# Edges scattered in units of 16 instead of 4, and blocks padded to one tile instead of a pair of tiles

### What does this kernel compute?

```python
q = (X @ Wq)[src]
k = (X @ Wk)[dst]
e = jnp.tanh(q + k)
scores = e @ Wphi
scores = scores - jnp.max(scores)
exp_scores = jnp.exp(scores)
denom = jax.ops.segment_sum(exp_scores, src, num_segments=N)
alpha = exp_scores / (denom[src] + 1e-09)
vy = (X @ Wy_w + Wy_b)[dst]
ve = e @ We
msg = alpha[:, None] * (vy + ve)
out = jax.ops.segment_sum(msg, src, num_segments=N)
...
x = _layernorm(x + out, axis=-1)
```

### Which lines change?

The unit of the scatter grows from 4 to 16 records, the group shrinks from 60 to 52 tiles (62 groups), and the chunk within a group grows from 20 to 28 tiles. There are then 4 scatters per group. Offsets count records instead of units, so a unit may begin at any record: each run is rounded up to whole units in the group, the part past its end is written too, and what the next group writes there covers it. So each group's scatters wait until those of the group before have landed. Unused units go to a stretch behind the list instead of being dropped by a bounds check. A block is padded to a multiple of 128 edges (with 15 records of room for the last unit) instead of 256. The two tiles of a pair can therefore belong to different blocks: TensorE writes two sums side by side and VectorE adds each to its block. The loop's branches ask for chunks of 16 tiles, and the lag is flushed in a tail of 6 steps in which no new pair starts. The constant `row1c` is made between fences 3 and 4 instead of at the start.

```diff
-UNIT = 4
+UNIT = 16
-SORT_CHUNK = 20
+SORT_CHUNK = 28
...
     TPG = min(NT, (PARTS * COLS - NB * (UNIT - 1)) // PARTS // PB * PB)
     NG = -(-NT // TPG)
...
-    max_units = (E + NG * NB * (UNIT - 1)) // UNIT
-    max_pairs = (max_units + NB * (UNITS_PER_PAIR - 1)) // UNITS_PER_PAIR
-    NP = -(-max_pairs // PAIRS_PER_CHUNK) * PAIRS_PER_CHUNK
+    GAP = UNIT - 1 + PARTS - 1
+    max_tiles = (E + NB * GAP) // PARTS
+    NP = -(-max_tiles // CHUNK) * PAIRS_PER_CHUNK
...
-    slist = nc.dram_tensor("sorted_list", (LU, UNIT), i32).ap()
+    slist = nc.dram_tensor("sorted_list", (LIST + PARTS * COLS, 1), i32).ap()
...
@@ tensor_plan
             for g in range(NG):
                 e.matmul(COLB[0:NE, g:g + 1], starts[0:1, g, :], ones[0:1, 0:1], start=True, stop=True)
-                made = e.matmul(COLB[0:NB, NG + g:NG + g + 1], units[0:1, g, :], ones[0:1, 0:1], start=True, stop=True)
+                made = e.matmul(COLB[0:NB, NG + g:NG + g + 1], counts[0:TPG, g, 0:NB], ones[0:TPG, 0:1], start=True, stop=True)
...
+            e.matmul(TOTROW[:, 0:NB], cupto[0:NB, NG - 1:NG].to_broadcast([NB, PARTS]), identf[0:NB, 0:NB], start=True, stop=True).then_inc(row_totals, 1)
@@ vector_plan
-            line.did(e.tensor_reduce(tot, units[:, :, :].rearrange("p g b -> p b g"), AX.X, ALU.add))
...
+            line.did(e.tensor_scalar(toti2, TOTROW[:, 0:NB], float(GAP), None, ALU.add))
...
@@ gpsimd_sort
             for g in range(NG):
                 e.wait_ge(group_merged, g + 1)
+                if g:
+                    e.wait_ge(units_moved, 16 * UNITS_PER_ROW * g)
                 for j in range(UNITS_PER_ROW):
                     o = g * UNITS_PER_ROW + j
                     e.indirect_dma_start(slist, bass.IndirectOffsetOnAxis(ap=dest[:, o:o + 1].bitcast(u32), axis=0),
-                                         sortd[:, g, j * UNIT:(j + 1) * UNIT], None, bounds_check=LU - 1, oob_is_err=False).then_inc(units_moved, 16)
+                                         sortd[:, g, j * UNIT:(j + 1) * UNIT], None).then_inc(units_moved, 16)
...
@@ in_parts
-        sure_pairs = -(-E // (PAIR * PARTS))
-        FIRST_ASKED = min(NC, -(-sure_pairs // PAIRS_PER_CHUNK) + 1)
+        SURE = min(NC, -(-NT // CHUNK))
...
+            def more(c):
+                end = c * PAIRS_PER_CHUNK
...
+                with e.If(used_tiles > c * CHUNK):
+                    part_of_pass(end, end + PAIRS_PER_CHUNK, end + PAIRS_PER_CHUNK)
+                    more(c + 1)
+                with e.Else():
+                    part_of_pass(end, end + TAIL, end)
...
@@ tensor_steps
                     for j in range(PAIR):
-                        made = e.matmul(SM[p % 2][:, 0:SUMS], ohw[:, p % 3, j, :], slot[:, r, j, A:SLOT], start=j == 0, stop=j == PAIR - 1)
+                        made = e.matmul(SM[p % 2][:, j * SUMS:(j + 1) * SUMS], ohw[:, p % 3, j, :], slot[:, r, j, A:SLOT], start=True, stop=True)
                     made.then_inc(totalled, 1)
@@ vector_steps
-                    else:
-                        e.wait_ge(accumulated, p)
-                    e.tensor_tensor(sums[:, bass.ds(b, SUMS)], sums[:, bass.ds(b, SUMS)], SM[p % 2][:, 0:SUMS], ALU.add).then_inc(accumulated, 1)
+                    for j in range(PAIR):
+                        t = p * PAIR + j
+                        b = e.snap(regs[t % CHUNK], min_val=0, max_val=(NB - 1) * SUMS)
+                        if t:
+                            e.wait_ge(accumulated, t)
+                        e.tensor_tensor(sums[:, bass.ds(b, SUMS)], sums[:, bass.ds(b, SUMS)], SM[p % 2][:, j * SUMS:(j + 1) * SUMS],
+                                        ALU.add).then_inc(accumulated, 1)
```

More of the change, by code:

```diff
@@ L57, in gnn_program @@
     g_tiles = [min(TPG, NT - g * TPG) for g in range(NG)]
-    max_units = (E + NG * NB * (UNIT - 1)) // UNIT
-    max_pairs = (max_units + NB * (UNITS_PER_PAIR - 1)) // UNITS_PER_PAIR
-    NP = -(-max_pairs // PAIRS_PER_CHUNK) * PAIRS_PER_CHUNK
+    GAP = UNIT - 1 + PARTS - 1
+    max_tiles = (E + NB * GAP) // PARTS
+    NP = -(-max_tiles // CHUNK) * PAIRS_PER_CHUNK
     NTS = NP * PAIR
-    LU = NTS * UNITS_PER_TILE
-    MAPC = 16
-    assert NP <= PARTS * MAPC and N + 1 < 1 << 14 and NB * (UNIT - 1) < PARTS * COLS // 2
+    LIST = NTS * PARTS
+    MAPC = 32
+    assert NTS <= PARTS * MAPC and N + 1 < 1 << 14 and NB * (UNIT - 1) < PARTS * COLS // 2
     NBL = 8
@@ L77, in gnn_program @@
     QUADS = SORT_CHUNK // PB
-    UNIT_BITS, UPP_BITS = UNIT.bit_length() - 1, UNITS_PER_PAIR.bit_length() - 1
-    assert UNIT == 1 << UNIT_BITS and UNITS_PER_PAIR == 1 << UPP_BITS
+    UNIT_BITS, TILE_BITS = UNIT.bit_length() - 1, PARTS.bit_length() - 1
+    assert UNIT == 1 << UNIT_BITS and PARTS == 1 << TILE_BITS
     table = nc.dram_tensor("table", (N + 1, ROW), f32).ap()
-    slist = nc.dram_tensor("sorted_list", (LU, UNIT), i32).ap()
+    slist = nc.dram_tensor("sorted_list", (LIST + PARTS * COLS, 1), i32).ap()
     ctx = ExitStack()
@@ L134, in gnn_program @@
         sortd = sb(sort, "sorted_groups", [PARTS, NG, COLS], i32)
-        counts = sb(sort, "tile_block_counts", [PARTS, NG, NBH * NBL], bf16)
+        dest = sb(sort, "unit_destinations", [PARTS, NG * UNITS_PER_ROW], i32)
+        base = sb(sort, "base_parts", [PARTS, 2, NG, NB], bf16)
+        counted = ExitStack()
+        counts = sb(counted, "tile_block_counts", [PARTS, NG, NBH * NBL], bf16)
         srcs = sb(early, "src_edges", [PARTS, NT], i32)
@@ L148, in gnn_program @@
         rest = sb(early, "q_rest", [PARTS, 2, GB, A], f32)
-        ZU = max(z for z in range(1, 65) if LU // PARTS % z == 0)
-        zeros = sb(early, "zero_units", [PARTS, ZU * UNIT], i32)
+        ZU = max(z for z in range(1, 129) if LIST // PARTS % z == 0)
+        zeros = sb(early, "zero_records", [PARTS, ZU], i32)
         tmp = sortd[:, :, :].rearrange("p g e -> p (g e)")[:, 0:NT]
@@ L421, in gnn_program @@
         early.close()
-        dest = sb(sort, "unit_destinations", [PARTS, NG * UNITS_PER_ROW], i32)
-        base = sb(sort, "base_parts", [PARTS, 2, NG, NB], bf16)
         plan = ExitStack()
-        units = sb(plan, "run_units", [PARTS, NG, NB], f16)
         starts = sb(plan, "run_starts", [PARTS, NG, NB + 1], f16)
@@ L430, in gnn_program @@
         unit_row = sb(plan, "unit_number_row", [PARTS, UPG], f16)
-        unit_no = sb(plan, "unit_number", [PARTS, UNITS_PER_ROW], f32)
+        unit_no = sb(plan, "unit_first_place", [PARTS, UNITS_PER_ROW], f32)
         ge = sb(plan, "unit_at_or_past_start", [PARTS, 2, UPG], f16)
-        map_ge = sb(plan, "pair_past_block", [PARTS, MAPC, NB], bf16)
+        map_ge = sb(plan, "tile_past_block", [PARTS, MAPC, NB], bf16)
         stepi = sb(plan, "steps_int", [PARTS, 3, NG], i32)
@@ L436, in gnn_program @@
         destf = sb(plan, "unit_destinations_f32", [PARTS, NG * UNITS_PER_ROW], f32)
-        pair_no = sb(plan, "pair_number", [PARTS, MAPC], f32)
-        bmf = sb(plan, "pair_block", [PARTS, MAPC], f32)
+        tile_no = sb(plan, "tile_number", [PARTS, MAPC], f32)
+        bmf = sb(plan, "tile_block", [PARTS, MAPC], f32)
         minus = sb(plan, "minus_the_one_before", [PARTS, PARTS], f32)
-        rowp = sb(plan, "row_block_pairs", [PARTS, 3, NB], f32)
+        rowp = sb(plan, "row_block_tiles", [PARTS, 2, NB], f32)
         colf = sb(plan, "col_starts_units", [PARTS, 6, NG], f32)
-        colp = sb(plan, "col_block_pairs", [PARTS, 4], f32)
-        colpi = sb(plan, "col_block_pairs_int", [PARTS, 1], i32)
-        colph = sb(plan, "col_block_pairs_f16", [PARTS, 1], f16)
+        colp = sb(plan, "col_block_tiles", [PARTS, 4], f32)
+        colpi = sb(plan, "col_block_tiles_int", [PARTS, 1], i32)
+        beforef = sb(plan, "before_f32", [PARTS, PARTS], f32)
         TOTS, BASES = [bank[6], bank[0]], [bank[7], bank[1]]
-        COLB, TOT, BASE = bank[4], bank[6], bank[7]
+        COLB, TOTROW, TOT, BASE = bank[4], bank[5], bank[6], bank[7]
         GH = 512 // (2 * UNITS_PER_ROW)
@@ L494, in tensor_plan @@
                 e.matmul(COLB[0:NE, g:g + 1], starts[0:1, g, :], ones[0:1, 0:1], start=True, stop=True)
-                made = e.matmul(COLB[0:NB, NG + g:NG + g + 1], units[0:1, g, :], ones[0:1, 0:1], start=True, stop=True)
+                made = e.matmul(COLB[0:NB, NG + g:NG + g + 1], counts[0:TPG, g, 0:NB], ones[0:TPG, 0:1], start=True, stop=True)
             made.then_inc(cols_turned, 1)
-            e.wait_ge(pairs_f16, 1)
-            e.matmul(BASE[0:NB, 0:1], before[0:NB, 0:NB], colph[0:NB, :], start=True, stop=True).then_inc(pairs_before, 1)
+            e.wait_ge(col_tiles_made, 1)
+            e.matmul(BASE[0:NB, 0:1], beforef[0:NB, 0:NB], colp[0:NB, 2:3], start=True, stop=True).then_inc(tiles_before, 1)
+            e.matmul(TOTROW[:, 0:NB], cupto[0:NB, NG - 1:NG].to_broadcast([NB, PARTS]), identf[0:NB, 0:NB], start=True, stop=True).then_inc(row_totals, 1)
             e.wait_ge(deltas_made, 1)
@@ L532, in vector_plan @@
```

(78 more changed lines are left out.)

88 lines of the change are left out of this document (37 added, 51 removed).

### Where does the old version spend its time?

The page is one execution under the profiler, slowest core; times in us unless marked ns, Lnnn a source line. Parts: engine busy times, 40 slices in busy tenths (PEclk is TensorE's granted clock), DMA queues, the critical chain, the costliest instruction groups (busy, mean ns, idle before and its releaser), DMA issues. The chain is left out here.

```text
span 6384.0 us, 122932 instructions
## 1 busy us (share of the span) xinstructions
PE 4918.2 (77%) x34109; PEld 3881.7 (61%) x34109; DVE 4060.8 (64%) x11294; ACT 2417.7 (38%) x8769; POOL 4361.1 (68%) x4273
## 2 busy tenths in 40 slices
PE   4969999995037777777777777787777777777776
PEld 4844444443036666666666666666666666666665
DVE  3379999996036666666666665666666665666656
ACT  2417777775013333333333333333333333333333
POOL 1007777777767777777777777777777777777770
PEclk8555555555568888888889898988888888888988
DMA  3100000000012222232223222222222222222234
GB/s 100 37 2 3 3 4 4 3 3 3 2 47 78 77 78 77 76 77 77 76 77 78 77 78 77 77 77 77 77 77 77 77 77 76 77 77 78 78 75 92
DMA packets 269309, 380.58 MB, mean 60 GB/s; under 512 B 105645, under 2 KB 213279, under 8 KB 268415
## 3 DMA queue, kind: packets, MB, share of 16 engines
q0 software_dynamic: 190464, 335.42, 20.8%
q1 hardware_dynamic: 49684, 25.80, 1.4%
q10 hardware_dynamic: 28522, 11.42, 0.7%
HBM read 357.96 MB, written 19.59 MB: 59 GB/s over the span
## 5 line engine op out<-in xcount | busy, mean ns | idle before, releaser
L940 POOL DMA_INDIRECT gathered<-table,dst_rows x3392 | 3313.8, 977 | 1095.7 <-issue 965.8
L984 PE MATMUL bank<-gathered,weighted_onehots 128*128 128x193 f32 x6764 | 1797.5, 395 | 2.0
L969 PE MATMUL bank<-gathered,identity_f 128*128 128x128 f32 x3388 | 952.6, 369 | 926.2 <-DMA gathered<-table,dst_rows 900.7
L790 POOL DMA_INDIRECT sorted_list<-sorted_groups,unit_destinations x864 | 1023.1, 1184 | 476.4 <-issue 476.4
L1028 DVE TENSOR_TENSOR e_times_phi<-gathered,phi 128x128 f32<-128x128 f32 x1693 | 494.9, 292 | 1299.6 <-ACT gathered L999 1294.0
L984 PEld LDWEIGHTS bank<-gathered,weighted_onehots 128*128 128x128 f32 x6764 | 1272.2, 222 | 21.9 <-issue 3.4
L969 PEld LDWEIGHTS bank<-gathered,identity_f 128*128 128x128 f32 x3388 | 613.5, 226 | 1103.3 <-DMA gathered<-table,dst_rows 1099.9
L999 ACT ACTIVATE gathered<-bank 128x128 f32<-128x128 f32 x1694 | 471.0, 278 | 1876.0 <-PE bank L974 1772.8
L994 ACT ACTIVATE src_onehots_T<-bank 128x256 bf16<-128x256 bf16 x1695 | 649.3, 383 | 1109.3 <-PE bank L959 1104.7
L1050 DVE TENSOR_SCALAR weighted_onehots<-row_to,src_in_block_f,edge_weight 128x128 f32<-128x128 f32 x3384 | 1031.7, 355 | 2.8
L974 PE MATMUL bank<-q_parts,src_onehots_T 128*128 x10164 | 1025.6, 210 | 6.6
(11 more groups left out here) (174 smaller groups left out, 2978.0 us busy)
## 6 DMA issues: line engine op xcount, KB each, us to landing
gathered<-table,dst_rows POOLq DMA_INDIRECT x3392
sorted_list<-sorted_groups,unit_destinations POOLq DMA_INDIRECT x864
table<-in_x ACTq DMA_DIRECT2D x4, 1562.5 KB
x_in<-in_x SPq DMA_DIRECT2D x24, 256.0 KB, 3.0
x_again<-in_x SPq DMA_DIRECT2D x48, 128.0 KB, 2.3
out<-out_rows SPq DMA_DIRECT2D x48, 128.0 KB, 1.9
table<-k_and_q ACTq DMA_DIRECT2D x24, 128.0 KB, 2.0
sorted_list<-zero_units ACTq DMA_DIRECT2D x1, 1776.0 KB, 13.4
```

What stands on the lines that cost most here:

```text
L790: e.indirect_dma_start(slist, bass.IndirectOffsetOnAxis(ap=dest[:, o:o + 1].bitcast(u32), axis=0), sortd[:, g, j * UNIT:(j + 1) * UNIT], N ...
L940: e.indirect_dma_start(slot[:, r, j, 0:ROW], None, table, bass.IndirectOffsetOnAxis(ap=gidx[:, t:t + 1].bitcast(u32), axis=0)).then_inc(ga ...
L969: e.matmul(K[:, 0:PAIR * A], identf[:, :], slot[:, r, :, 0:A], start=True, stop=False)
L984: made = e.matmul(SM[p % 2][:, 0:SUMS], ohw[:, p % 3, j, :], slot[:, r, j, A:SLOT], start=j == 0, stop=j == PAIR - 1)
```

### How fast was the old version?

| | before |
|---|---|
| median of 3 runs | 6395.52 us (6391.07 to 6401.46) |
| the profiled execution | 6385.81 us, span 6384.0 us |
| PE busy | 4918.2 us (77%) |
| DVE busy | 4060.8 us (64%) |
| ACT busy | 2417.7 us (38%) |
| POOL busy | 4361.1 us (68%) |
| scatters (L790) | 864, 1023.1 us busy |
| gathers (L940) | 3392, 3313.8 us busy |

### What was predicted before the run?

VectorE was taken to bound the sort, with GpSimd's scatters trailing, and GpSimd's gathers the tile loop. 240 + 124 + 45 - 15 - 5 - 10 = 379 us less gave about 6015 us, between 5945 and 6090 us.

### Did it help?

The edit saved 6.1% of the run time.

The changed kernel takes 6008.77 us, the median of 9 runs (5995.79 to 6046.09), against 6393.76 us for the kernel before, run again beside it. The ratio is 0.9394, with a 95% interval of 0.9369 to 0.9419: 385 us less by the medians. The profiled execution after took 6015.87 us, with a span of 6014.1 us; that is 369.9 us less than the span before.

What follows compares the result with a forecast made beforehand.

Steps and rivals of the forecast that it cites:

- the 240 us behind the sort: After the sort: GpSimd's trailing scatters, from about 1550 to 1800 us less the last four, go, saving 240 us.
- waiting for the group before costs nothing: In the sort: a group's four scatters take some 7 us with landing, below roughly 17 us for sorting 52 tiles.
- 96 gathers fewer at 1.295 us each are 124 us: Loop over the tiles: 3296 gathers instead of 3392, at 1.295 us each, save 124 us.
- the forecast's count of tiles: Loop over the tiles: 3223 plus about 0.6 for each of 98 blocks, some 3283 tiles, in chunks of 16 3296 gathers.
- the second addition stays under GpSimd's time and costs 10 us of stalls: Loop: VectorE's 0.356 us more a pair gives about 2.1 of 2.59 us, below GpSimd; 10 us allowed for stalls.
- the forecast's strongest way to a slower kernel: Loop: VectorE's chain becomes the bound, 2.85 us a pair instead of 2.59, giving back 430 us: 6445 us; slower 0.04.
- the plan's fewer matmuls and the dropped reduction give 45 us: In the plan: 864 matmuls of 54 us become 248 and a 9 us reduction goes, saving 45 us.
- eight more groups cost 15: Counting and plan: eight more groups add 15 us.
- the sort itself: In the sort: larger chunks save about what more groups cost.
- The flush after the last gather: End of the loop: flushing the lag after the last gather adds 5 us.

### Why was the prediction right?

The forecast was 6015 us in a range of 5945 to 6090 us; 6008.77 us was measured. The main cause of the gain is the number of scatters: GpSimd no longer trails behind the sort. Between the last merge of a group and the end of the last scatter 259.6 us had passed with all other engines idle; 5.3 us pass now. With units of 4 put back into the changed kernel (864 scatters instead of 248) it took 6385.61 us instead of 6008.77 us, and the scatters ended 352 us later. That this is also the time of the kernel before is a coincidence: such a kernel keeps the 82 us that the loop gained, and loses 77 us because each group now waits for the one before.

- The step that the 240 us behind the sort go, because four scatters fit under the sorting of a group: right; 254 us went. What counts is whether a group's scatters fit under its sorting, not their number: with units of 8, and so 216 scatters more, the kernel took 35 us more, of which some 17 lie behind the last merge, and with 864 GpSimd is the later engine in nearly every group.
- The step that waiting for the group before costs nothing: right at four scatters per group, where GpSimd waits for VectorE's merge before every group (some 688 us between the first group and the last). With sixteen it showed as 105.5 us in 52 waits, since nothing covers it.
- The step that 96 gathers fewer at 1.295 us each are 124 us: right in number, 3392 to 3296, and in that the loop's time follows the gathers. With blocks padded to pairs again there were 3328 gathers, and the kernel took 49 us more, the gathers' stretch 47 us, against 42 us for 32 gathers at 1.310 us. So the finer padding of the blocks is a third of this term; the other 64 gathers went because the padding of each run to whole units no longer stays in the list, which the forecast's count of tiles held without saying so. Of the 124 us 93.5 arrived, because each gather became 10 ns slower: 4314.9 us over 3295 intervals are 1.310 us, where 4408.4 us over 3391 were 1.300 us.
- The step that the second addition stays under GpSimd's time and costs 10 us of stalls: VectorE, busy 71% of the loop, did not become the bound (the forecast's strongest way to a slower kernel, in which VectorE's chain sets 2.85 us a pair, did not happen; it gave no row for the 2.85 us, and a pair took 2.62 us), but the size was off: 31 us, from 3295 gathers at 9.5 ns more. That size is known to some 15 us: three kernels with this same loop and other units or padding took 1.311 to 1.314 us a gather, one execution each. The term had looked for stalls in VectorE's chain; the loss lies inside the gathers. Put alone into the kernel before, the second addition cost 49 us (6437.61 against 6388.31 us) and raised the gather's mean from 977 to 994 ns. A gather that starts during VectorE's one-hot operation of a chunk (1.22 us, once in 8 pairs) ends only 0.81 to 1.03 us after that operation. One starts during nearly every such operation, but before the change 0.76 us into it on average, after it 0.64 us, and with the additions alone 0.57 us; so it takes 1.36, 1.55 and 1.63 us instead of the usual 0.95 us. With that operation cut to a 128th the changed kernel took 5899.97 us, and 5896.54 us with one addition per pair: then the second addition is free. Why a gather starts earlier in the operation with VectorE's new rhythm was not tested.
- The step that the plan's fewer matmuls and the dropped reduction give 45 us, and eight more groups cost 15: net 30 us forecast, 24.5 us measured at the last merge. Of these only 18.8 us come from the counting and the plan (the first group is merged at 475.6 us instead of 494.4), and 5.7 us from the sort itself, which the forecast had put at nothing. The destination matmuls lost 616 of 864, but the stretch is then paced by VectorE's 62 comparisons (19.2 us busy): it takes 23 us instead of 55, where the matmuls alone would have left 17. Eight more groups cost about 21 us: the counting ends 10 us later, and VectorE then waits 21.7 instead of 10.1 us for TensorE to turn starts and counts into columns.
- The flush after the last gather was put at 5 us, and 7.9 us were measured; with other units or padding and the same flush it was 0.9 to 4.6 us, so the term is within its spread. Reading the list back became 6 us shorter, which no term held; its cause was not looked into.

Stage by stage the sum is -24.5 -254.3 -6.3 -93.5 +7.9 +0.8 = -369.9 us, the difference of the spans of two single executions; the medians differ by 385 us. The errors of the terms, 14 and 6 us more than forecast behind the sort, 21 us fewer in the loop, cancelled in part. That the total came within 6 us of the difference of the medians is therefore partly luck; that it lay in the range is not.

### What carries over to other kernels?

Where an indirect DMA is one of many, look at what its issue costs on GpSimd and not at its bytes: here a scatter of 128 units took 1.18 us of GpSimd with 16 bytes a unit and 1.19 us with 64, and bigger units paid until a group's scatters fitted under the other engines' work on the group, and little beyond that (35 us from units of 8 to units of 16). Work added to an engine with time to spare can still cost time: look at what it shifts against the engine that bounds the loop. And where records are padded at two levels, count both: here the padding of the runs gave back twice what that of the blocks did. Here the 128x2048 one-hot operation of VectorE cost 109 us of the kernel's time, more than the 96 gathers that the change saved; that is about what moving it off VectorE could give at best, and moving it was not tried.

### What did the hardware show that was not expected?

VectorE's one-hot operation (TENSOR_TENSOR, both inputs in SBUF, 1.22 us) holds back a gather that GpSimd starts during it until the operation is done: in the whole loop each of the 212 such gathers before and of the 203 after ended 0.81 to 1.03 us after the operation's end, and so took up to 2.2 us instead of 0.95 us. Every gather of over 1.3 us in the stretches looked at was one that overlapped it (50 before, with a mean of 1.77 us, 76 after, with 1.94 us), and there was none among 2378 when the operation was cut short. In the other direction nothing was held: between 2000 and 5600 us of the kernel after, 123 of these operations began with a gather under way and took 1.22 us, as the 49 others did. The sort fits, though nothing was changed there to test it: scatters took 1254 ns on average between 500 and 1500 us, beside a full VectorE, and 972 ns after 1541 us, with VectorE idle.

```profile
L790 POOL DMA_INDIRECT sorted_list<-sorted_groups,unit_destinations x634 | 794.8, 1254 | 206.5 <-issue 206.5
```

```profile
L790 POOL DMA_INDIRECT sorted_list<-sorted_groups,unit_destinations x200 | 194.3, 972 | 66.3 <-issue 66.3
```

The Trainium skill, in "SBUF — State Buffer", section "SBUF: two separate sides", says that VectorE and GpSimd share a pair of ports as an exclusive lock for the whole instruction, which a VectorE operation with two SBUF inputs takes against a GpSimd operation that reads SBUF. The traces agree for the gathers: one that started 0.24 us into the one-hot operation took 1.79 us and ended 0.81 us after it. The additions of the block sums, whose second input is in PSUM, ran beside 68% of the gathers of usual length in the kernel after, and the gathers that started during one and met no one-hot operation took 0.945 us on average between 2000 and 5600 us, as did those that started beside an idle VectorE.

Waiting until one group's scatters have landed before the next group's start costs about 2 us a group where it is not covered: 105.5 us in 52 waits with sixteen scatters per group.
